# Gathering a graph layer's first 320 edge columns before the degrees are known: setup and first edge stage as one program

## The chip, the cores and the metric

The kernel runs on one core of a Trainium2 chip. The metric is the device time of one execution in microseconds (us). Each figure called a time of the kernel is the median of several executions, and the trace is of one more, profiled execution.

## The reference, cut to what matters

Four graph layers follow each other on 12,500 nodes with 64 features and 212,500 edges sorted by destination. The change touches the first layer only:

```python
deg_out = jnp.maximum(segment_sum(ones, edge_src), 1.0)
deg_in  = jnp.maximum(segment_sum(ones, edge_dst), 1.0)
w = rsqrt(deg_out)[edge_src] * rsqrt(deg_in)[edge_dst]
h_out = segment_sum(h[edge_src] * w[:, None], edge_dst)
x = layernorm(x + h_out)
```

## The kernel before, in words

The edges are laid out as 128 partitions by 1664 columns (COLS). A chunk is 64 columns (STEP), so a stage over the edges has 26 chunks (CHUNKS). Each stage of the kernel is a block of its own, closed by a barrier over all engines. Three of them matter here.

**setup_phase** counts how often each node occurs as a source. A node's number is split in a high part (98 values) and a low part (128 values). For each group of 32 columns (GRP) DVE writes two one-hot tiles in bf16, `oh_hi` (L108) and 22 of the 32 columns of `oh_lo` (L111), by comparing an iota tile in SBUF with the numbers in SBUF. ACT writes the other 10 columns of `oh_lo` as signs (L123). PE then adds up 32 products of a `oh_hi` column and a `oh_lo` column in PSUM (L138). Both one-hot tiles have two slots, so DVE and ACT work one group ahead of PE. When the 52 groups are done DVE reads the counts out (L228 to L231), SP stores them to DRAM and loads them back in node order (L184, L187), ACT and DVE turn them into 1/sqrt (L250, L236), DVE multiplies the node table x by them in seven parts (L240), and SP stores the parts as `table0` (L191). POOL only makes constants in this block.

**sum_phase** with **first_extra** is the first edge stage. POOL gathers, for each column, 128 rows of `table0` with one indirect DMA (L272), 64 of them a chunk, into one of two row slots. DVE runs 64 segmented scans a chunk, one per feature (L364), and SP stores the result to `run_sum` (L303). Before each chunk's scans DVE makes the one-hots of two groups of the destinations' histogram (L108, L111), whose products PE adds. The flags `keep` that the scans read are copied to PSUM first (L335). ACT fills two DRAM tables with zeros for later layers (L425, L431), in steps tied to that histogram. POOL's next chunk may start when the scans two chunks back are done.

**segments_phase** turns the destinations' counts into row numbers (L477 to L498). **carry_phase** (its first load is L549) and the other layers follow, and they are not changed.

The order of the work is that of the program of each engine. There is no planner.

Of the kernel before, what the change touches and what calls it, by code (L numbers as in the profile page):

```python
# [27 lines left out]
P = 128  # L28
# [4 lines left out]
STEP = 64  # L33
# [11 lines left out]
GRP = 32  # L45
GPC = STEP // GRP
OWN = GRP * 11 // 16
HI = NPAD // P
BIG = 1.0e30
# [51 lines left out]
def onehot_rows(dve, nc, ch, k, hist, made, used):  # L101
# [5 lines left out]
    cols = ds(ch * STEP + k * GRP, GRP)  # L107
    nc.vector.tensor_tensor(hist["oh_hi"][:, s, :, :], hist["iota"][:, 0:HI, :],  # L108
                            hist["hi"][:, cols].unsqueeze(1).to_broadcast([P, HI, GRP]), ALU.is_equal)
    own = hist["own"]  # L110
    nc.vector.tensor_tensor(hist["oh_lo"][:, s, :, 0:own], hist["iota"][:, :, 0:own],  # L111
                            hist["lo"][:, ds(ch * STEP + k * GRP, own)].unsqueeze(1).to_broadcast([P, P, own]),
                            ALU.is_equal).then_inc(made, 1)


def sign_rows(act, nc, g, ch, k, hist, made, used):
# [5 lines left out]
    for u in range(hist["own"], GRP):  # L122
# [5 lines left out]
def onehot_products(pe, nc, ch, k, hist, made, used, made_signs=None):  # L128
# [4 lines left out]
    for u in range(GRP):  # L133
        if u == hist["own"]:

            pe.wait_ge(made_signs, ch * GPC + k + 1)
        c0 = 0 if u < hist["own"] else P
# [17 lines left out]
def setup_phase(nc, io, g, dram):  # L155
    with ExitStack() as stack:
        m = Memory(nc, stack, "setup")
        hist = dict(oh_hi=m.sb("oh_hi", [P, 2, HI, GRP], BF16), oh_lo=m.sb("oh_lo", [P, 2, P, GRP], BF16),
                    iota=g["iota"], hi=m.sb("hi", [P, COLS], BF16), lo=m.sb("lo", [P, COLS], BF16),
                    minus_lo=m.sb("minus_lo", [P, COLS]), count=m.ps("count", [P, 512]), own=OWN)  # L160
        src = m.sb("src", [P, COLS], U32)
        part = m.sb("part", [P, COLS], U32)
        number = m.sb("number", [P, 1])
        zero = m.sb("zero", [P, 2 * P], BF16)
        counts = m.sb("counts", [P, P])
        signs = m.sb("signs", [P, P + 1])
        deg = m.sb("deg", [P, BLKS])
        root = m.sb("root", [P, BLKS])
        x = m.sb("x", [P, BLKS, FEAT])
        s_src, s_x = m.sem("src_in"), m.sem("x_in")  # L170
        s_const, s_zero, s_dve = m.sem("constants"), m.sem("zeros"), m.sem("dve")
        s_made, s_used, s_open = m.sem("onehots_made"), m.sem("onehots_used"), m.sem("count_open")
        s_all, s_counts, s_deg_out, s_deg_in = m.sem("count_done"), m.sem("counts"), m.sem("deg_out"), m.sem("deg_in")
        s_signs, s_low = m.sem("signs_made"), m.sem("low_parts")
# [33 lines left out]
        def _(dve):  # L208
# [12 lines left out]
            with dve.Fori(0, CHUNKS) as ch:  # L221
                for k in range(GPC):
                    onehot_rows(dve, nc, ch, k, hist, s_made, s_used)
# [1561 lines left out]
```

## Time and profile before

| | us |
|---|---|
| median of 3 runs (9990.54 to 10002.33) | 9996.64 |
| the profiled execution's own time | 10002.6 |
| its span, first to last instruction | 10000.8 |
| setup_phase | 0 to 400 |
| first edge stage | 400 to 2608 |
| segments_phase | 2608 to 2616.5 |

Times in the rows below are counted from the start of the span. Busy time is what an engine worked, without the waits. A group of instructions is named by its line in the kernel, its engine and operation, and the tiles that it writes and reads.

### The profile page before, as it was taken

The numbers are of one execution on the slowest core, as the hardware profiler recorded it, in microseconds if no ns is written. First come the engines' busy times: TensorE is split into PE (matmuls) and PEld (weight loads), VectorE is DVE, ScalarE is ACT, GpSimd is POOL, SyncE is SP. The second block draws the span as 40 slices with busy tenths as digits, with TensorE's granted clock in tenths as the row PEclk, the third lists the DMA queues.
The fourth block names the chain that finished last, engine by engine and source line by source line (L and its number), as shares of the span: only waits on it lengthen the run. The fifth ranks groups of instructions, "written<-read, shape, count | busy, mean of one in ns | idle before, by whom it ended". The sixth has DMA issues, their size and how long they took to land. (4 is left out here: it accounts for less than half of the span.)

```text
span 10000.8 us, 69512 instructions
## 1 busy us (share of the span) xinstructions
PE 2930.4 (29%) x13986; PEld 2186.0 (22%) x13986; DVE 4375.6 (44%) x13095; ACT 1082.0 (11%) x1706; POOL 7022.5 (70%) x7263
## 2 busy tenths in 40 slices
PE   9511111111100000000019920000023666666661
PEld 9511111111100000000003310000012444444441
DVE  4423222222413333333352222222236998989885
ACT  9400000000000000000027710000000000000000
POOL 0277777777677777777657777777757777777764
PEclk9999999999855555555559965555566776777775
DMA  0133333333212222222236632222214444444431
GB/s 16 57 103 103 103 103 103 103 103 103 84 31 67 77 66 66 66 66 66 61 105 235 221 102 52 52 60 52 52 45 141 141 138 144 132 132 142 132 105 51
DMA packets 328989, 944.75 MB, mean 94 GB/s; under 512 B 153959, under 2 KB 174571, under 8 KB 298152
## 3 DMA queue, kind: packets, MB, share of 16 engines
q0 software_dynamic: 232128, 246.24, 13.1%
q1 hardware_dynamic: 73720, 355.55, 9.4%
q10 hardware_dynamic: 23024, 341.90, 8.7%
q14 instruction: 104, 0.85, 0.0%
q8 instruction: 13, 0.21, 0.0%
HBM read 504.51 MB, written 438.68 MB: 94 GB/s over the span
## 5 line engine op out<-in xcount | busy, mean ns | idle before, releaser
L272 POOL DMA_INDIRECT edges_rows<-table,edges_idx x4992 | 4817.4, 965 | 1930.5 <-issue 1927.8
L364 DVE TENSOR_TENSOR_SCAN edges_run<-edges_keep,edges_run,edges_rows 128x64 f32 x3328 | 870.4, 336 | 3174.9 <-DMA edges_rows<-x,edges_idx 1622.2
L272 POOL DMA_INDIRECT edges_rows<-x,edges_idx x1664 | 1570.0, 944 | 532.4 <-issue 506.8
L138 PE MATMUL edges_count<-edges_oh_lo,edges_oh_hi 128*98 128x128 bf16 x1664 | 375.2, 400 | 1757.0 <-DVE edges_oh_lo L111 1757.0
L364 DVE TENSOR_TENSOR_SCAN edges_at<-edges_factors,edges_at 128x64 f32<-128x64 f32 x3432 | 844.7, 329 | 0.0
L138 PEld LDWEIGHTS edges_count<-edges_oh_lo,edges_oh_hi 128*98 128x98 bf16 x1664 | 365.8, 247 | 1766.2 <-DVE edges_oh_lo L111 1766.2
L1008 PE MATMUL edges_score<-edges_w_edge,edges_attr 128*128 128x32 f32 x416 | 93.9, 402 | 1998.2 <-DMA edges_attr<-in_e 1998.2
L1584 PE MATMUL edges_turned<-g_ident,edges_rows 128*128 128x128 f32 x1664 | 505.7, 395 | 517.4 <-DMA edges_rows<-table,edges_idx 418.7
L954 DVE TENSOR_TENSOR edges_delta<-edges_rows,edges_at 128x256 f32<-128x256 f32 x26 | 11.4, 439 | 1307.7 <-DMA edges_rows<-table,edges_idx 1307.7
L1008 PEld LDWEIGHTS edges_score<-edges_w_edge,edges_attr 128*128 128x128 f32 x416 | 90.6, 331 | 2001.6 <-issue 2001.6
L626 PE MATMUL carry_ps<-g_ident,carry_both 128*68 128x128 f32 (+1 forms) x10 | 3.0, 421 | 1705.0 <-DVE carry_rpk L572 1705.0
L1599 PE MATMUL edges_keys<-edges_w_kv,edges_weight 128*128 128x128 f32 x1664 | 399.3, 328 | 305.6 <-DVE edges_weight L1487 305.5
L1584 PEld LDWEIGHTS edges_turned<-g_ident,edges_rows 128*128 128x128 f32 x1664 | 325.3, 245 | 687.6 <-issue 462.3
L1587 PE MATMUL edges_turned<-g_ident,edges_at 128*64 128x128 f32 x3328 | 456.3, 362 | 0.0
L364 DVE TENSOR_TENSOR_SCAN edges_run<-edges_falls,edges_run,edges_rows 128x64 f32 x1664 | 437.0, 336 | 29.4 <-issue 12.6
L364 DVE TENSOR_TENSOR_SCAN edges_run<-edges_factors,edges_run 128x64 f32<-128x64 f32 x1728 | 428.8, 330 | 0.0
L1599 PEld LDWEIGHTS edges_keys<-edges_w_kv,edges_weight 128*128 128x128 f32 x1664 | 303.8, 228 | 349.7 <-DVE edges_weight L1487 317.4
L626 PEld LDWEIGHTS carry_ps<-g_ident,carry_both 128*68 128x68 f32 (+1 forms) x10 | 1.1, 152 | 1706.2 <-DVE carry_rpk L572 1706.2
L1599 PE MATMUL edges_values<-edges_w_kv,edges_weight 128*128 128x128 f32 x1664 | 372.6, 311 | 0.0
L138 PE MATMUL setup_count<-setup_oh_lo,setup_oh_hi 128*98 128x128 bf16 x1664 | 367.6, 398 | 13.3 <-DVE setup_oh_lo L111 13.3
L138 PEld LDWEIGHTS setup_count<-setup_oh_lo,setup_oh_hi 128*98 128x98 bf16 x1664 | 367.2, 247 | 13.6 <-DVE setup_oh_lo L111 13.6
L123 ACT ACTIVATE setup_oh_lo<-g_rownum,setup_minus_lo 128x128 bf16<-128x128 f32 x520 | 308.2, 1059 | 0.3
(277 smaller groups left out, 5036.4 us busy)
## 6 DMA issues: line engine op xcount, KB each, us to landing
run_softmax<-edges_run SPq DMA_DIRECT2D x52, 2304.0 KB, 8.4
at_dst<-edges_zeros ACTq DMA_DIRECT2D x26, 4224.0 KB
edges_at<-at_dst ACTq DMA_DIRECT2D x26, 4224.0 KB, 13.3
run_sum<-edges_run SPq DMA_DIRECT2D x52, 2048.0 KB, 6.7
edges_rows<-table,edges_idx POOLq DMA_INDIRECT x4992, 2.5
edges_attr<-in_e ACTq DMA_DIRECT2D x26, 2048.0 KB
weight<-edges_weight ACTq DMA_DIRECT2D x26, 2048.0 KB
edges_weight<-weight SPq DMA_DIRECT2D x26, 2048.0 KB
```

The lines of the kernel that those rows point to most:

```text
L123: last = nc.scalar.activation(hist["oh_lo"][:, s, :, u], g["rownum"][:, :], ACT.Sign, bias=hist["minus_lo"][:, ds(ch * STEP + k * GRP + u, ...
L138: last = nc.tensor.matmul(hist["count"][0:HI, c0:c0 + P], hist["oh_hi"][:, s, :, u], hist["oh_lo"][:, s, :, u], start=False, stop=False, s ...
L272: pool.indirect_dma_start(out=rows[:, slot, u, 0:width], out_offset=None, in_=table, in_offset=bass.IndirectOffsetOnAxis(ap=idx[:, slot, u ...
L364: return nc.vector.tensor_tensor_scan(out=flat[:, ds(f + rw, STEP, rw)], data0=keep, data1=dflat[:, ds(df, STEP, dw)], initial=flat[:, ds( ...
L626: last = nc.tensor.transpose(ps[0:sums, n * P:(n + 1) * P], both[:, plane, :], g["ident"][:, :])
L954: step(nc.vector.tensor_tensor(fall, rows[:, h, :, FEAT:FEAT + HEADS], at[:, h, 1:STEP + 1, :], ALU.add))
L1008: last = nc.tensor.matmul(score[:, h, k * 8 * HEADS:(k + 1) * 8 * HEADS], attr[:, h, k, :], w_edge[:, :], start=True, stop=True)
L1584: nc.tensor.matmul(out, rows[:, h, j:j + 2, :].rearrange("p a f -> p (a f)"), g["ident"][:, :], start=True, stop=False, skip_group_check=True)
L1587: last = nc.tensor.matmul(out[a * FEAT:(a + 1) * FEAT, :], at[:, h, 1 + j + a, FEAT:2 * FEAT], g["ident"][:, :], start=False, stop=a == 1, ...
L1599: last = nc.tensor.matmul(bank[:, i % 2, k * P:(k + 1) * P], weight[:, h, 4 * i + k, :], w_kv[:, part * P:(part + 1) * P], start=True, sto ...
```

## The change

The setup, the first edge stage and segments_phase become one block, first_phase, so no barrier stands between them.

POOL waits for the sources' numbers only, and then gathers the first 5 chunks (RAW, 320 columns) from the input x, unscaled, while the sources' histogram is still being made. The other 21 chunks are gathered from `table0` as before, after its seven stores. There are six row slots (RING) in place of two. The scans now work in place in these slots, and the next gather into a slot waits for the slot's store and for the chunk after it to be scanned.

The factor of each of the first 320 columns of edges is found by a table look-up on PE and DVE, two columns at a time. The counts stay in a 98x128 tile, `scale`, after 1/sqrt. For a column PE spreads the high and low parts of its 128 numbers over all partitions (`spread`), DVE compares them with the partition's rank (`match`), PE multiplies `scale` with the one-hots of the high part (`picked`), DVE masks that with the one-hots of the low part (`masked`), and PE sums over the partitions (`factor`). DVE then multiplies the gathered rows by the factors before the scans.

GRP falls from 32 to 16, so a chunk has 4 groups and ACT makes 5 of the 16 columns. The one-hots' numbers are copied to PSUM as fp32 first. The destinations' histogram is made in 13 steps of two chunks each, before the scans of chunks 6 to 18, and the row numbers before those of chunk 20. The zero fill is tied to the scans, one piece a chunk from chunk 0 on. All of it but the two histograms' loops is written out without loops.

```diff
-GRP = 32
+GRP = 16
+RAW, RING = 5, 6
+PAIRS_RAW = STEP // 2
+HIST = RAW + 1
+def chunk_numbers(dve, nc, ch, h, hist, copied, used):
+    dve.wait_ge(used, ch * GPC + 1)
+    for n, part in enumerate(("hi", "lo")):
+        nc.vector.tensor_copy(hist["numbers"][:, h, n, :], hist[part][:, ds(ch * STEP, STEP)]).then_inc(copied, 1)
+    dve.wait_ge(copied, 2 * ch + 2)
 def onehot_rows(...)
-    nc.vector.tensor_tensor(hist["oh_hi"][:, s, :, :], hist["iota"][:, 0:HI, :],
-                            hist["hi"][:, cols].unsqueeze(1).to_broadcast([P, HI, GRP]), ALU.is_equal)
+    hi, lo = hist["numbers"][:, h, 0, k * GRP:(k + 1) * GRP], hist["numbers"][:, h, 1, k * GRP:k * GRP + own]
+    nc.vector.tensor_tensor(hist["oh_hi"][:, s, :, :], hist["iota"][:, 0:HI, :],
+                            hi.unsqueeze(1).to_broadcast([P, HI, GRP]), ALU.is_equal)
...
+def raw_products(pe, nc, g, t, c, s_bc, s_match, s_pick, s_mask, s_col):
+    base = c * PAIRS_RAW
+    for n in range(PAIRS_RAW + 3):
+        if n < PAIRS_RAW:
+            if n >= 2:
+                pe.wait_ge(s_match, base + n - 1)
+            for a in range(2):
+                j = 2 * n + a
+                last = nc.tensor.matmul(t.spread[:, n % 2, a * 2 * P:(a + 1) * 2 * P],
+                                        t.identb[0:STEP, j:j + 1].to_broadcast([STEP, P]), t.turned[:, c, :],
+                                        start=True, stop=True)
+            last.then_inc(s_bc, 1)
+        if 1 <= n <= PAIRS_RAW:
+            if n >= 3:
+                pe.wait_ge(s_mask, base + n - 2)
+            pe.wait_ge(s_match, base + n)
+            nc.tensor.matmul(t.picked[:, (n - 1) % 2, 0:2 * P], t.scale[:, :], t.match[:, (n - 1) % 2, 0:2 * P],
+                             start=True, stop=True).then_inc(s_pick, 1)
+        if n >= 3:
+            pe.wait_ge(s_mask, base + n - 2)
+            for a in range(2):
+                j = 2 * (n - 3) + a
+                last = nc.tensor.matmul(t.factor[:, j:j + 1], t.masked[:, (n - 3) % 3, a * P:(a + 1) * P],
+                                        g["ones"][:, 0:1], start=True, stop=True)
+            last.then_inc(s_col, 1)
+def raw_factors(dve, nc, t, c, s_bc, s_match, s_pick, s_mask, s_col):
+    for n in range(PAIRS_RAW + 1):
...
+            nc.vector.tensor_scalar(t.match[:, n % 2, :].rearrange("p (q a e) -> p a q e", a=2, q=2),
+                                    t.spread[:, n % 2, :].rearrange("p (a q e) -> p a q e", a=2, q=2),
+                                    t.rank[:, :], None, ALU.is_equal).then_inc(s_match, 1)
...
+            nc.vector.tensor_tensor(t.masked[:, i % 3, :], t.match[:, i % 2, 2 * P:4 * P], t.picked[:, i % 2, 0:2 * P],
+                                    ALU.mult).then_inc(s_mask, 1)
+    dve.wait_ge(s_col, base + PAIRS_RAW)
 first_phase, POOL:
+            pool.wait_ge(s_src, 16)
+            for ch in range(CHUNKS):
+                k = ch % RING
+                if ch == RAW:
+                    pool.wait_ge(s_store, 16 * PARTS)
+                if ch >= RING:
+                    pool.wait_ge(s_out[k], 16 * (ch // RING))
+                    pool.wait_ge(s_scan, ch - RING + 2)
+                for u in range(STEP):
+                    pool.indirect_dma_start(out=rows[:, k, u, :], out_offset=None,
+                                            in_=io["x"] if ch < RAW else dram["table0"], ...
 DVE, after the seven parts of x are scaled:
+            for ch in range(CHUNKS):
+                if ch == HIST:
+                    segment_rows()
+                if HIST <= ch < HIST + CHUNKS // 2:
+                    for h in range(2):
+                        chunk_numbers(dve, nc, 2 * (ch - HIST) + h, h, hist, s_dnum, s_dused)
+                        for n in range(GPC):
+                            onehot_rows(dve, nc, 2 * (ch - HIST) + h, h, n, hist, GRP, s_dmade, s_dused)
...
+                if ch == HIST + CHUNKS // 2 + 1:
+                    node_rows()
+                step(nc.vector.tensor_copy(t.keep[:, ch % 2, :], g["keep"][:, ch * STEP:(ch + 1) * STEP]))
+                if ch < RAW:
+                    raw_factors(dve, nc, t, ch, *raw)
+                dve.wait_ge(s_rows[k], 16 * STEP * (ch // RING + 1))
+                if ch < RAW:
+                    step(nc.vector.tensor_tensor(rows[:, k, :, :], rows[:, k, :, :], bc(t.factor, FEAT), ALU.mult))
+                if ch:
+                    dve.wait_ge(s_scan, ch)
+                for f in range(FEAT):
+                    line = rows[:, k, :, :].rearrange("p j f -> p (j f)")[:, ds(f, STEP, FEAT)]
+                    last = nc.vector.tensor_tensor_scan(out=line, data0=t.keep[:, ch % 2, :], data1=line, ...
+                last.then_inc(s_scan, 1)
 ACT, after the histogram:
+            for ch in range(CHUNKS):
+                act.wait_ge(s_scan, ch)
...
+                act.dma_start(wide[:, ch * z:(ch + 1) * z, :], zero_row.to_broadcast([P, z, ZROWS * QROW])).then_inc(s_zeros, 16)
 program:
-        setup_phase(nc, io, g, dram)
-        sum_phase(nc, io, g, dram, "edges1", dram["table0"], first_extra)
-        segments_phase(nc, io, g, dram)
+        first_phase(nc, io, g, dram)
```

## Rows read from the trace of the kernel before

**Rows 1.** The page: busy tenths of POOL and PE's granted clock in 40 slices.

```profile
POOL 0277777777677777777657777777757777777764
PEclk9999999999855555555559965555566776777775
```

**Rows 2.** Groups of the setup: count, busy us, mean ns, idle before and releaser.

```profile
L138 PE MATMUL setup_count<-setup_oh_lo,setup_oh_hi 128*98 128x128 bf16 x1664 | 367.6, 398 | 13.3 <-DVE setup_oh_lo L111 13.3
L108 DVE TENSOR_TENSOR setup_oh_hi<-g_iota,setup_hi 128x3136 bf16<-128x3136 bf16 x52 | 93.2, 1793 | 187.3 <-PE setup_count L138 187.3
L111 DVE TENSOR_TENSOR setup_oh_lo<-g_iota,setup_lo 128x2816 bf16<-128x2816 bf16 x52 | 84.2, 1620 | 0.0
```

**Rows 3.** Timeline, start of the setup: start us, us, what, idle before.

```profile
6.37 1.03 DVE L145 TENSOR_SCALAR setup_part<-setup_src 128x1664 uint32<-128x1664 uint32 x1
...
14.93 45.33 PE L138 MATMUL setup_count<-setup_oh_lo,setup_oh_hi 128*98 128x128 bf16 x204 [13.32 <-DVE setup_oh_lo L111]
```

**Rows 4.** Timeline, end of the setup to the first gather.

```profile
382.35 0.39 PE L261 MATMUL setup_count<-setup_zero 128*98 128x256 bf16 x1
...
388.66 7.11 DVE L240 TENSOR_TENSOR setup_x<-setup_x,setup_root 128x896 f32<-128x896 f32 x7
...
404.21 1.10 POOL L272 DMA_INDIRECT edges_rows<-table,edges_idx  x1 [398.61 <-issue]
```

**Rows 5.** A gather beside a one-hot (timeline), and the later stage's gathers (page, groups).

```profile
425.18 2.28 DVE L111 TENSOR_TENSOR edges_oh_lo<-g_iota,edges_lo 128x4096 bf16<-128x4096 bf16 x1
426.38 1.90 POOL L272 DMA_INDIRECT edges_rows<-table,edges_idx  x1 [0.30 <-issue]
...
L272 POOL DMA_INDIRECT edges_rows<-x,edges_idx x1664 | 1570.0, 944 | 532.4 <-issue 506.8
```

**Rows 6.** Groups of the edge stage, 400 to 2590 us, and one chunk's scans.

```profile
L272 POOL DMA_INDIRECT edges_rows<-table,edges_idx x1664 | 1668.4, 1003 | 905.4 <-issue 905.4
L364 DVE TENSOR_TENSOR_SCAN edges_run<-edges_keep,edges_run,edges_rows 128x64 f32 x1630 | 426.3, 336 | 1525.5 <-DMA edges_rows<-table,edges_idx 1500.0 <-issue 17.2
...
492.77 17.05 DVE L364 TENSOR_TENSOR_SCAN edges_run<-edges_keep,edges_run,edges_rows 128x64 f32 x64 [61.18 <-DMA edges_rows<-table,edges_idx]
```

**Rows 7.** Timeline, end of the edge stage to carry_phase.

```profile
2581.49 2.15 DVE L364 TENSOR_TENSOR_SCAN edges_run<-edges_keep,edges_run,edges_rows 128x64 f32 x8 [58.88 <-DMA edges_rows<-table,edges_idx]
...
2597.86 2.14 DVE L364 TENSOR_TENSOR_SCAN edges_run<-edges_keep,edges_run,edges_rows 128x64 f32 x8 [0.20 <-issue]
...
2616.53 0.33 SPq L549 DMA_DIRECT2D carry_end<-run_sum  x1
```

**Rows 8.** Groups, one instruction each: a copy from PSUM, a bf16 matmul.

```profile
L228 DVE COPY setup_signs<-setup_count 98x128 f32<-98x128 f32 x1 | 0.3, 294 | 10.9 <-PE setup_count L261 10.9
...
L445 PE MATMUL edges_count<-edges_zero 128*98 128x128 bf16 x1 | 0.3, 285 | 0.0
```

**Rows 9.** Later stages: DVE with one operand in PSUM, and a gather beside it.

```profile
L1487 DVE TENSOR_TENSOR edges_weight<-edges_turned,edges_weight 128x512 f32<-128x512 f32 x208 | 142.3, 684 | 127.2 <-PE edges_turned L1587 122.4 <-DVE edges_cut L1481 3.0
...
7431.07 0.88 DVE L1198 TENSOR_TENSOR nodes_y<-nodes_out,nodes_b 128x128 f32<-128x128 f32 x4
7431.15 0.94 POOL L645 DMA_INDIRECT nodes_acc<-run_sum,g_lastrow  x1 [0.30 <-issue]
```

**Rows 10.** Timeline of PE, fp32: one column, transposes, 128 columns at both levels.

```profile
2610.33 0.50 PEld L508 LDWEIGHTS segments_total<-segments_upto,g_below 128*128 128x128 f32 x2 [77.58 <-DVE segments_upto L479]
...
2653.11 1.76 PE L720 MATMUL nodes_turned<-g_ident,nodes_x 128*128 128x128 f32 x7 [24.01 <-DVE nodes_x L687]
...
8024.65 0.64 PE L1599 MATMUL edges_values<-edges_w_kv,edges_weight 128*128 128x128 f32 x2
8025.08 0.64 PE L1599 MATMUL edges_keys<-edges_w_kv,edges_weight 128*128 128x128 f32 x2
...
8031.45 0.39 PE L1599 MATMUL edges_keys<-edges_w_kv,edges_weight 128*128 128x128 f32 x2
8031.67 0.39 PE L1599 MATMUL edges_values<-edges_w_kv,edges_weight 128*128 128x128 f32 x2
```

More of the change, by code:

```diff
@@ L176, in setup_phase @@
+        s_rows = [m.sem(f"rows{k}") for k in range(RING)]
+        s_out = [m.sem(f"out{k}") for k in range(RING)]
+        raw = s_bc, s_match, s_pick, s_mask, s_col
         block = stack.enter_context(nc.Block())
+        store = dram["run_sum"].rearrange("(p j) f -> p j f", p=P)
         @block.sync
         def _(sp):
-            sp.dma_start(src[:, :], io["src"][:, 0:COLS]).then_inc(s_src, 16)
-            sp.dma_start(x[:, :, :], io["x"].rearrange("(p b) f -> p b f", p=P)).then_inc(s_x, 16)
+            sp.dma_start(t.src[:, :], io["src"][:, 0:COLS]).then_inc(s_src, 16)
+            sp.dma_start(x[:, :, :], node_view(io["x"])).then_inc(s_x, 16)
@@ L225, in _ @@
+            with dve.Fori(0, CHUNKS // 2) as c:
+                for h in range(2):
+                    chunk_numbers(dve, nc, 2 * c + h, h, hist, s_num, s_used)
+                    for k in range(GPC):
+                        onehot_rows(dve, nc, 2 * c + h, h, k, hist, OWN, s_made, s_used)
             dve.wait_ge(s_all, 1)
-            step(nc.vector.tensor_copy(signs[0:HI, 1:P + 1], hist["count"][0:HI, P:2 * P]))
-            step(nc.vector.tensor_scalar(signs[0:HI, 0:1], signs[0:HI, P:P + 1], -1.0, None, ALU.mult))
@@ L230, in _ @@
[L230 to L231 removed]
+            step(nc.vector.tensor_copy(t.signs[0:HI, 1:P + 1], hist["count"][0:HI, P:2 * P]))
+            step(nc.vector.tensor_scalar(t.signs[0:HI, 0:1], t.signs[0:HI, P:P + 1], -1.0, None, ALU.mult))
+            step(nc.vector.tensor_tensor(t.counts[0:HI, :], t.signs[0:HI, 1:P + 1], t.signs[0:HI, 0:P], ALU.subtract))
@@ L252, in _ @@
+            act.wait_ge(s_zeros, 16 * (CHUNKS + 1))
         @block.tensor
         def _(pe):
-            pe.wait_ge(s_zero, 1)
-            nc.tensor.matmul(hist["count"][0:HI, 0:2 * P], zero[:, 0:HI], zero[:, :], start=True, stop=False,
+            pe.wait_ge(s_low, 1)
+            for c in range(RAW):
+                if c >= 2:
+                    pe.wait_ge(s_turned, c - 1)
+                for a, part in enumerate(("hi", "lo")):
+                    last = nc.tensor.matmul(t.spread[0:STEP, c % 2, a * P:(a + 1) * P], hist[part][:, c * STEP:(c + 1) * STEP],
+                                            t.identb[:, :], start=True, stop=True)
+                last.then_inc(s_turn, 1)
@@ L257, in _ @@
+            nc.tensor.matmul(hist["count"][0:HI, 0:2 * P], t.zero[:, 0:HI], t.zero[:, :], start=True, stop=False,
                              skip_group_check=True)
```

350 lines of the change are left out of this document (184 added, 166 removed).

## The prediction

> **What bounds the kernel now.** I read the page's slices first: in the first of them (250 us each) POOL does nothing, and from the third on it is some three quarters busy [rows 1]. So I went to the groups of instructions stage by stage, and to the timeline at the stages' seams. The front of the kernel is two stretches in a row: a setup of 404 us that PE's histogram sets, and a stage that POOL's 1664 gathers set.
>
> The setup: PE's 1664 products take 367.6 us, 14.14 us a chunk; DVE's one-hots need 93.2 + 84.2 us of that time and DVE waits 187.3 us for PE [rows 2]. It starts at 14.93 us, its last product ends near 382, the scaled table is made by 395.8, and the first gather starts at 404.21 [rows 3, 4].
>
> The stage: a gather takes 944 ns and 506.8 / 1664 = 0.30 us pass to the next, 1.248 us together, in the later stage that has no one-hots. Beside a bf16 one-hot it takes 1.90 us [rows 5]. Over the first stage the mean is 1003 ns, 59 ns more, which is 98 us for 1664 gathers; POOL waits for nothing but its own issue, and DVE 1500 us for rows [rows 6]. So 1664 x 1.248 = 2077 us of gathering and 98 us of contention take POOL from 404 to 2579. After the last rows come eight loops of eight scans, from 2581.49 to 2600.0, and the store, the barriers and segments_phase until carry_phase starts at 2616.53 [rows 7].
>
> **The sum.** I follow the path to 2616.53 in the new order.
>
> 1. Start of the histogram. The new turning of five chunks (10 small matmuls, 5 PSUM copies, each round about 0.5 us by a copy of 294 ns and a matmul of 285, the two partly side by side [rows 8]) and two small tiles put about 3.3 us ahead of the first product.
>
> 2. Pace of the histogram. PE still has 32 products per 32 columns: 14.14 us a chunk. DVE now compares bf16 with fp32 from PSUM. The trace has no such mix. Its nearest rows are fp32: seven multiplies of 896 elements in SBUF in 7.11 us and four of 128 with an operand in PSUM in 0.88 us, so 1.016 and 0.22 us from start to start: 1.04 ns an element and 0.09 us fixed; the 684 ns of a single one of 512 with PSUM are 0.15 us and the same 1.04 ns [rows 4, 9]. A group is 98x16 + 128x11 = 2976 elements, 3.1 us, plus 0.2 us fixed after overlap and 0.1 us of waiting: 3.4 us, with 0.4 us of number copies a chunk 14.0 us. That is level with PE's 14.14. With two slots a late group isn't caught up, so I add 0.3 us a chunk, 8 us in all (ends: 0, as PE hides it; 26 x 1.5 = 39 if the fixed parts don't overlap). Last product: 382 + 3.3 + 8 = 393.5.
> The row from PSUM, 294 ns for 128 elements, is level with the 0.15 + 128 x 1.04 ns = 0.28 us of that line [rows 8], so I charge PSUM nothing. The Trainium skill (VectorE: DVE Perf Modes, the section on the TRN2 errata) charges 120 cycles in place of 58 for a PSUM source; by that estimate eight one-hots a chunk would cost 26 x 8 x 65 ns = 13 us more, and the sum would be 9670. The measurement goes against it.
>
> 3. Table. From the last product to the scaled x were 13.4 us (382.4 to 395.8). The 1/sqrt of the count tile lies in the shadow of the counts' trip to DRAM. Then the flags: a cast, a compare over 1663, small steps, 3.6 us at 1.04 ns an element and less. DVE begins the first factors at D = 393.5 + 13.4 + 3.6 = 410.5. POOL by then has done its 320 gathers: from 6.4 (the numbers' load has landed when DVE splits them [rows 3]) 399.4 us, plus at most 12 us beside DVE's splitting and the scaling of x. The new zero fill, 4.2 MB in the midst of the table's stores, may delay chunk 5 by some 10 us. All that is hidden as long as step 4 is the later one.
>
> 4. The factors. Per pair of columns DVE compares 512 (0.69 us) and masks 256 (0.42 us), about 1.0 us after overlap. PE has two bf16 matmuls of 256 columns, one fp32 of 256 and two fp32 of one column. The trace has fp32 matmuls of 128 columns at both levels of the clock: 2 x 0.43 us a piece at 1.2 GHz would be 256 columns, 2 x 0.22 at 2.4 (from starts 8024.65 to 8025.08 and 8031.45 to 8031.67) [rows 10]. bf16 needs a quarter of the fp32 time, 0.21 us low (0.84 ns a column, worked out below, against 3.4). One column costs the loading of the weights twice: 0.25 each in 0.50 [rows 10]. At the low level: 2 x 0.21 + 0.86 + 2 x 0.50 = 2.28 us a pair; at the high level half of it, 1.14, and with the handshakes beside DVE's 1.0 some 1.25 us.
> Which level? The page says full clock until slice 11 [rows 1]. But the seven transposes at 2653 take 0.25 us each, in a stretch said to be at full clock, where the 8031 row has 0.11, and the histogram's closing matmul of 256 bf16 columns took 0.39 us where the edge stage's of 128 took 0.285 [rows 10, 4, 8]: 0.84 ns a column, which is 1.2 GHz. So 368 us of unbroken products did not bring the high clock, and the records of the front don't show it. In the factors PE streams 1.28 of 2.28 us; in the histogram 0.107 of 0.22. I take the low level.
> A raw chunk on DVE is then R = 32 x 2.28 + 1.5 (last pair) + 4.4 (scaling 4096 elements) + 17.05 (64 scans [rows 6]) + 0.3 = 96.2 us.
>
> 5. The stall of POOL. Chunk 5 is gathered at once. Chunk 6 needs chunks 0 and 1 scanned: D + 2R = 603. With R over 80 us each of chunks 7, 8, 9 waits for the next raw chunk, chunk 9 starts at D + 5R = 891.5, and from there DVE has 34 us of one-hots and 17 us of scans per chunk against POOL's 79.9: POOL sets the pace again. The one-hots read one operand from PSUM in the plain mode, so gathers aren't held up. Nearest row: beside the PSUM operand's L1198 a gather takes 0.94 us [rows 9]. Seventeen chunks: 891.5 + 17 x 79.9 = 2249.8.
> What the contention rule is matters here. The gather of 1.90 us was held by a compare of two SBUF tiles [rows 5]. The Trainium skill (SBUF — State Buffer, "Who interferes with whom") has it that such an instruction contends with GpSimd's reads, yet infers that it doesn't hold up descriptors. Were that so, moving the numbers to PSUM would give nothing, and 98 us of the gain would be missing.
>
> 6. Queues and moved steps. SP's queue keeps the seven table stores first and then the 26 chunk stores, each waiting for its scans; its 27 loads of indices are gone, since the gathers read the numbers already in SBUF. The store of a slot has five chunks to land before its slot is asked for. ACT's queue now holds the zero pieces behind waits on the scans; behind them wait only the destinations' counts, after chunk 19, needed for chunk 20 at the earliest, with DVE idle some 28 us a chunk: cost nothing. The loops written out save DVE 0.2 us each; what fetching their code costs no row of a written-out DVE stretch this long shows, and POOL's written-out gathers later run at the same 1.25 us, so I take nothing, and 20 us as the upper end.
>
> 7. Tail: landing 1.3, scans 17.05 without loop gaps (before 18.5), then 8 us of store and barrier as before; segments_phase's 8.5 us are gone, its steps done beside gathers. Carry starts at 2276.
>
> Gain: 2616.5 - 2276 = 340 us. The profiled execution took 10002.6 us, 6 us over the median; I apply the gain to the median: 9996.6 - 340 = **9657 us**. The layers behind are unchanged. Of the gain 398 us is the start of POOL, 98 the contention, some 10 segments and loops; given back are about 165 us of stall.
>
> **Rivals.**
> - *High clock in the factors.* R = 32 x 1.25 + 23 = 63 us, under 80, so POOL waits only for chunk 6, D + 2R = 536.5, then 20 x 79.9: 2134.5; carry at 2161, gain 456: **9541 us**. For it: in the later stage sustained fp32 work brought the high level within some 6 us [rows 10]. Against it: step 4's share. The Trainium skill (TensorE: Matmul & The Clock Gate, "What's actually happening") says that activity releases the throttle; by that the factors should run at 2.4 GHz. Chance 0.28.
> - *The handshake is serial.* If each pair takes 3.5 us (spread, match, pick, mask, sum in a row less a little overlap), R = 134, D + 5R = 1080.5, carry at 2465: **9846 us**. Against it: two and three slots. Chance 0.09.
> - *The new one-hots hold the gathers after all*, so that the change doesn't do what it moves the numbers for. A one-hot of 2.28 us holds a gather by 0.96 us, some 0.47 of its time with the others like it [rows 5]. 104 groups of 4.1 us beside the gathers of the stage cost 200 us, and those of the sources' histogram delay chunk 5 by 28 us beyond the factors: **9885 us**. Chance 0.07.
> - *Slower than before: DVE becomes the histogram's bound.* If the mix of bf16 and fp32 from PSUM ran under half rate, 2.24 ns an element, a group would take 7.0 us. The sources' histogram would last 359 us longer, and a chunk with two destination chunks 85 us, 5.4 over POOL's, 13 times: gain 340 - 359 - 70: **10086 us**. It decides from 6.6 us a group on. Against it: 1.04 ns an element with a PSUM operand [rows 9]. Chance 0.03.
>
> **The numbers.** Low clock 0.50, high 0.28, serial 0.09, gathers held 0.07, slower 0.03, and 0.03 for a mix. A measurement of this kernel tells 0.2% (20 us) from no change; all cases but the fourth rival lie far beyond: faster 0.96, same 0.01, slower 0.03. The range takes in the first two and what lies between, with 10 us under the high clock, and goes up to 9790 for pairs of up to 3.1 us (5 x 32 x 0.8 = 130 us): 9530 to 9790. The low clock's own range is 9630 to 9720.
>
> **What would show it.** The first gather near 6.5 us; one-hots near 1.8 us with gathers beside them at 0.94; the last source product near 393; spread matmuls 0.21 us and pairs 2.28 us apart; chunk 6's first gather near 603 and chunk 9's near 891; carry_phase's first load near 2276. Pairs at 1.25 us and one stall alone mean the high clock; gathers at 1.9 us the held port; one-hots of 3 us the last rival.

## The result, and the profile after

| | before | after |
|---|---|---|
| median, us | 9997.81 (9990.54 to 10002.33, 4 runs) | 9673.01 (9671.55 to 9674.39, 4 runs) |
| the profiled execution | 10002.6 | 9671.55 |
| its span | 10000.8 | 9669.7 |
| first load of carry_phase starts at | 2616.5 | 2294.2 |

The changed kernel takes 0.9676 of the time [0.9659, 0.9693]: 324.8 us less, where 340 were forecast. By the profiled executions the gain is 331.0 us, of which 322.3 are there when carry_phase begins, and 8.7 come behind it, in the last layer.

The timeline of the changed kernel: the first gather, the first product, one group of the sources' histogram with the copies of the next chunk, the closing product, and the scaling of x. Columns: start us, us, engine, line, operation; in brackets the engine's idle time before it.

```profile
5.39 2.02 POOL L321 DMA_INDIRECT first_rows<-in_x,first_src  x1 [1.49 <-DMA first_src<-in_src]
...
16.96 0.79 PE L149 MATMUL first_count<-first_oh_lo,first_oh_hi 128*98 128x128 bf16 x2 [3.77 <-DVE first_oh_lo L123]
...
381.45 1.79 DVE L121 TENSOR_TENSOR first_oh_hi<-first_iota,first_flags 128x1568 bf16<-128x1568 bf16 x1 [0.44 <-PE first_count L149]
383.15 1.62 DVE L123 TENSOR_TENSOR first_oh_lo<-first_iota,first_flags 128x1408 bf16<-128x1408 bf16 x1
385.31 0.23 DVE L110 CAST first_flags<-first_hi 128x64 f32 x1 [0.54 <-PE first_count L149]
...
400.82 0.23 DVE L110 CAST first_flags<-first_hi 128x64 f32 x1 [0.55 <-PE first_count L149]
...
419.76 0.39 PE L505 MATMUL first_count<-first_zero 128*98 128x256 bf16 x1
...
426.15 4.10 DVE L373 TENSOR_TENSOR first_x<-first_x,first_root 128x896 f32<-128x896 f32 x4
```

POOL starts where it was expected, 399 us sooner than before [rows 4]. The one-hots have the forecast length: 1.79 + 1.62 = 3.41 us a group, against 3.4. But a chunk lasts 400.82 - 385.31 = 15.51 us, not 14.44, and the closing product is at 419.76, not 393.5.

The same timeline in the first raw chunk (one pair of columns from `spread` to `spread`), and at the first scaling and the chunks that POOL had to wait for:

```profile
436.79 1.41 DVE L243 TENSOR_SCALAR first_match<-first_spread,first_rank 128x512 f32<-128x512 f32 x2
...
442.77 0.61 PE L214 MATMUL first_spread<-first_turned,first_identb 64*128 64x256 bf16 x2
443.30 1.22 PE L222 MATMUL first_picked<-first_match,first_scale 128*128 128x256 f32 x2
443.41 0.75 DVE L243 TENSOR_SCALAR first_match<-first_spread,first_rank 128x512 f32<-128x512 f32 x1 [0.76 <-PE first_spread L214]
443.89 1.19 PEld L228 LDWEIGHTS first_column<-g_ones,first_masked 128*128 128x128 f32 x4
445.10 0.61 PE L214 MATMUL first_spread<-first_turned,first_identb 64*128 64x256 bf16 x2
445.49 0.94 POOL L321 DMA_INDIRECT first_rows<-table,first_src  x1 [38.40 <-DMA table<-first_x]
...
511.62 4.42 DVE L443 TENSOR_TENSOR first_rows<-first_rows,first_column 128x4096 f32<-128x4096 f32 x1 [1.93 <-PE first_column L228]
...
607.41 15.58 DVE L448 TENSOR_TENSOR_SCAN first_rows<-first_flags,first_rows 128x64 f32<-128x64 f32 x64
623.74 0.94 POOL L321 DMA_INDIRECT first_rows<-table,first_src  x1 [98.66 <-DVE first_rows L448]
718.75 0.94 POOL L321 DMA_INDIRECT first_rows<-table,first_src  x1 [15.43 <-DVE first_rows L448]
813.78 0.94 POOL L321 DMA_INDIRECT first_rows<-table,first_src  x1 [15.44 <-DVE first_rows L448]
908.80 0.95 POOL L321 DMA_INDIRECT first_rows<-table,first_src  x1 [15.43 <-DVE first_rows L448]
```

A pair comes every 2.33 us, by PE's pace at 1.2 GHz, and a raw chunk every 95.0 us (718.75 to 813.78). Chunks 6 to 9 each wait for a raw chunk's scans, and after 908.80 nothing holds POOL up until the end of the stage:

```profile
2271.21 15.58 DVE L448 TENSOR_TENSOR_SCAN first_rows<-first_flags,first_rows 128x64 f32<-128x64 f32 x64 [64.17 <-DMA first_rows<-table,first_src]
2286.81 0.33 SPq L294 DMA_DIRECT2D run_sum<-first_rows  x1
2294.20 0.34 SPq L660 DMA_DIRECT2D carry_end<-run_sum  x1
```

Last, the groups of POOL's gathers in the changed kernel, up to 2700 us (count, busy us, mean ns, idle before and its releasers), to be held against the 1003 ns of [rows 6]:

```profile
L321 POOL DMA_INDIRECT first_rows<-table,first_src x1344 | 1271.2, 946 | 591.4 <-issue 408.0 <-DVE first_rows L448 145.0 <-DMA table<-first_x 38.4
L321 POOL DMA_INDIRECT first_rows<-in_x,first_src x320 | 304.5, 952 | 98.7 <-issue 97.2 <-DMA first_src<-in_src 1.5
```

POOL's waits for slots are 145.0 us in four pieces; the 38.4 us for the table lie in the shadow of the factors, since chunk 6 could not have begun before 623.7 anyway. So the whole path up to carry_phase is D (when DVE begins the factors), five raw chunks of length R, and 17 chunks of gathers.

### The profile page after: what moved, and what is told of

Same layout as the page of the kernel before. It is cut to its first block and busy times, and to the rows that moved or that the text cites. A ratio compares the mean times of both kernels' runs of the same rounds, so it can differ in the third digit from the quotient of the medians.

```text
span 9669.7 us, 68825 instructions
## 1 busy us (share of the span) xinstructions
PE 3370.1 (35%) x15276; PEld 2494.8 (26%) x15276; DVE 4936.4 (51%) x13712; ACT 1090.1 (11%) x1707; POOL 6926.2 (72%) x7263
## 5 line engine op out<-in xcount | busy, mean ns | idle before, releaser
L530 POOL DMA_INDIRECT edges_rows<-table,edges_idx x3328 | 3149.3, 946 | 1020.8 <-issue 1019.9
L321 POOL DMA_INDIRECT first_rows<-table,first_src x1344 | 1271.2, 946 | 591.4 <-issue 408.0
L622 DVE TENSOR_TENSOR_SCAN edges_run<-edges_keep,edges_run,edges_rows 128x64 f32 x1664 | 434.9, 335 | 1648.7 <-DMA edges_rows<-x,edges_idx 1622.2
L149 PE MATMUL first_count<-first_oh_lo,first_oh_hi 128*98 128x128 bf16 x3328 | 813.8, 420 | 389.6 <-DVE first_oh_lo L123 386.0
L149 PEld LDWEIGHTS first_count<-first_oh_lo,first_oh_hi 128*98 128x98 bf16 x3328 | 771.2, 260 | 431.9 <-DVE first_oh_lo L123 429.9
L448 DVE TENSOR_TENSOR_SCAN first_rows<-first_flags,first_rows 128x64 f32<-128x64 f32 x1664 | 401.6, 324 | 605.1 <-DMA first_rows<-table,first_src 379.0
L622 DVE TENSOR_TENSOR_SCAN edges_run<-edges_falls,edges_run,edges_rows 128x64 f32 x1664 | 436.8, 335 | 29.4 <-issue 12.4
L123 DVE TENSOR_TENSOR first_oh_lo<-first_iota,first_flags 128x1408 bf16<-128x1408 bf16 (+1 forms) x208 | 405.2, 1948 | 0.0
L121 DVE TENSOR_TENSOR first_oh_hi<-first_iota,first_flags 128x1568 bf16<-128x1568 bf16 x208 | 371.4, 1786 | 43.7 <-PE first_count L149 41.9
```

The lines of the kernel that those rows point to most:

```text
L149: last = nc.tensor.matmul(hist["count"][0:HI, c0:c0 + P], hist["oh_hi"][:, s, :, u], hist["oh_lo"][:, s, :, u], start=False, stop=False, s ...
L321: pool.indirect_dma_start(out=rows[:, k, u, :], out_offset=None, in_=io["x"] if ch < RAW else dram["table0"], in_offset=bass.IndirectOffse ...
L448: last = nc.vector.tensor_tensor_scan(out=line, data0=t.keep[:, ch % 2, :], data1=line, initial=rows[:, (ch - 1) % RING, STEP - 1, f:f + 1 ...
L530: pool.indirect_dma_start(out=rows[:, slot, u, 0:width], out_offset=None, in_=table, in_offset=bass.IndirectOffsetOnAxis(ap=idx[:, slot, u ...
L622: return nc.vector.tensor_tensor_scan(out=flat[:, ds(f + rw, STEP, rw)], data0=keep, data1=dflat[:, ds(df, STEP, dw)], initial=flat[:, ds( ...
```

## The experiments

The theory is that path. It has these terms, each of which one or two runs change alone: the pace of the histogram, R with its clock, the number of slots, and the undisturbed gathers. "Before" and "after" name the two kernels; each run was timed beside the kernel before, whose medians were 9995 to 10003 us, so a difference of less than some 8 us between runs timed apart says nothing. A run's interval is that of its ratio.

**1. Smaller groups alone, in the kernel before.** `-GRP = 32` / `+GRP = 16`.

> The kernel before with groups of 16 columns in place of 32 and nothing else; the one-hots stay bf16 in SBUF and DVE keeps a large reserve. Theory (each handover between DVE, ACT and PE costs PE about 0.2 us, and twice as many are made): the sources' histogram goes from 14.14 to about 14.6 to 15.0 us a chunk, the setup gets 12 to 24 us longer, total 10010 to 10025 us. Rival (what slowed the histogram of the changed kernel is DVE's number copies and its operand in PSUM): 14.1 us a chunk as before, total unchanged within 5 us.

9975.56 us, ratio 0.9974 [0.9963, 0.9985]. The timeline, DVE in the setup:

```profile
340.11 0.97 DVE L108 TENSOR_TENSOR setup_oh_hi<-g_iota,setup_hi 128x1568 bf16<-128x1568 bf16 x1 [1.86 <-PE setup_count L138]
341.01 0.99 DVE L111 TENSOR_TENSOR setup_oh_lo<-g_iota,setup_lo 128x1408 bf16<-128x1408 bf16 x1
343.87 0.98 DVE L108 TENSOR_TENSOR setup_oh_hi<-g_iota,setup_hi 128x1568 bf16<-128x1568 bf16 x1 [1.87 <-PE setup_count L138]
```

DVE waits 1.87 us of each 3.76 for PE, and ACT, which makes the other 5 columns, some 0.6 us, so neither is the bound, and yet a chunk takes 4 x 3.76 = 15.04 us in place of 14.14. The products of 50 to 350 us, in this run and in the kernel before (count; shortest, median and longest in ns; first and last start):

```profile
L138 PE MATMUL setup_count<-setup_oh_lo,setup_oh_hi x1278: 411/416/416, 49.8 to 349.9; 128*98 128x128 bf16 x183
L138 PE MATMUL setup_count<-setup_oh_lo,setup_oh_hi x1361: 393/398/402, 49.7 to 349.9; 128*98 128x128 bf16 x195
```

In the same 300 us there are 1278 products and not 1361: one every 0.235 us and not every 0.221. From 200 to 216 us their starts, read in steps of 0.01 us, lie 0.23 to 0.24 us apart throughout, at the changes of slot too (0.21 to 0.23 in the kernel before). So the theory's handovers cost PE nothing that shows; each product got slower. What the edit changes for a product is the layout of the one-hot tiles: the elements of a column lie 32 bytes apart in place of 64. That this stride is the cause is argued, no run changes it alone. The 0.90 us a chunk are most of what the forecast of the pace missed.

The total went the other way than expected. The setup's closing product comes 21 us later (403.7 against 382.35), but the gathers beside the shorter one-hots took 974 ns in the mean against 1003 [rows 6], 48 us less over the stage.

**2 and 3. The gathers and where the numbers lie.** In the kernel before the one-hots' numbers are copied to PSUM as fp32, chunk by chunk as the changed kernel does it, with groups of 32 still:

```diff
+        nc.vector.tensor_copy(hist["numbers"][:, h, n, :], hist[part][:, ds(ch * STEP, STEP)]).then_inc(copied, 1)
...
-                            hist["hi"][:, cols].unsqueeze(1).to_broadcast([P, HI, GRP]), ALU.is_equal)
+                            hi.unsqueeze(1).to_broadcast([P, HI, GRP]), ALU.is_equal)
```

In the changed kernel they are fp32 in SBUF:

```diff
-        self.numbers = self.flags[:, 0:4 * STEP].rearrange("p (h n j) -> p h n j", h=2, n=2)
+        self.numbers = m.sb("numbers", [P, 2, 2, STEP])
```

> The kernel before with the one-hots' numbers first copied to PSUM as fp32, groups of 32. Theory (a compare with one operand in PSUM never holds a gather): gathers of the first edge stage at a mean of 944 to 950 ns in place of 1003, the stage some 95 us shorter, the setup 368 to 385 us long, total about 9905 to 9920 us. Rival (the gathers are held by DVE's writes or by how long DVE is busy): mean still 1000 ns or more, total 9997 or longer since DVE's one-hots take twice as long.

> The changed kernel with the fp32 numbers of the one-hots in SBUF in place of PSUM, so that DVE's compare has two operands in SBUF but runs in the plain mode at one element a cycle. Theory (two SBUF operands hold the gathers, as the multiplies of two fp32 tiles do): gathers beside one-hots take up to 1.9 us, the first 320 gathers end only near 600 us, each chunk beside two destination chunks takes 80 + 15 us, total 9673 + 150 to 230, so 9820 to 9900 us. Rival (only the fast bf16 mode holds them): gathers at 946 ns, total 9673.

Before with PSUM: 9919.69 us, ratio 0.9915 [0.9899, 0.9932]; its copies make the setup's closing product 9 us later (391.28). After with SBUF: 9852.18 us, ratio 0.9849 [0.9829, 0.9869], 179 us more than the changed kernel. The groups of the gathers, first of the one and then of the other:

```profile
L278 POOL DMA_INDIRECT edges_rows<-table,edges_idx x1664 | 1575.5, 947 | 913.8 <-issue 913.8
```

```profile
L321 POOL DMA_INDIRECT first_rows<-table,first_src x1344 | 1448.4, 1078 | 443.7 <-issue 408.6 <-DVE first_rows L448 35.1
L321 POOL DMA_INDIRECT first_rows<-in_x,first_src x320 | 452.0, 1412 | 98.7 <-issue 97.2 <-DMA first_src<-in_src 1.4
```

The one-hots of run 3 take the same 1.79 and 1.62 us as those from PSUM. Only the memory of one operand differs, and a gather beside them goes from 952 to 1412 ns. The Trainium skill (SBUF — State Buffer, "Who interferes with whom") has a two-operand instruction contend with GpSimd's reads of SBUF, and infers that it doesn't stall the writing of descriptors. These two runs agree with the first: the gather, whose row numbers lie in SBUF, is held. Whether the reading of them or the writing of descriptors is held, they don't tell, so the inference stays open; what the prediction drew from it, that moving the numbers would then give nothing, doesn't follow.

**4. No factors.** The changed kernel without `raw_products`, `raw_factors` and the multiply of the first 320 columns, which stay unscaled.

> The changed kernel without the factors: PE's and DVE's look-up and the multiply of the first 320 columns are left out, so those columns are summed unscaled. Theory (POOL's stall between chunk 5 and chunk 9 is wholly that of the factors): POOL waits only for the table, chunk 5 starts near 445 and the rest without a gap, the last rows come near 445 + 21 x 79.9 = 2123 in place of 2271, total 9673 - 147 = 9526 us. Rival (the table's stores or the slots' stores would hold POOL by themselves): a stall of more than 20 us stays after chunk 5, total 9550 or more.

9532.58 us, ratio 0.953 [0.951, 0.9549]. POOL's waits in the first stage, from the view of waits (us, times, longest):

```profile
POOL first_rows L321 <- issue: 506.4, 1662, 0.3
POOL first_rows L321 <- DMA table<-first_x: 38.0, 1, 38.0
```

The look-up costs 140.4 us, which are the waits for slots (145.0) and no more.

**5 to 7. Slots, copies and raw chunks.**

```diff
 a_ring7:   RAW, RING = 5, 7
 a_ring7c:  RAW, RING = 5, 7, and in chunk_numbers:
-    dve.wait_ge(used, ch * GPC + 1)
 a_raw4:    RAW, RING = 4, 6
```

> The changed kernel with 7 row slots in place of 6. Theory (POOL stalls because a gather into a slot waits for scans that the factors hold up, 95 us a raw chunk): one chunk more is gathered before the first such wait, chunk 6 starts near 525 at once, chunk 7 near 624, chunk 10 (in place of 9) near 909, and the end comes one chunk of gathers earlier: 9673 - 80 = 9593 us. Rival (POOL is held by the store of the slots or by DVE itself, whose scans are then late anyway): less than 20 us gained, 9655 us or more.

> As the last, and the copies of the one-hots' numbers to PSUM no longer wait for PE's last group but only for DVE itself. Theory (0.53 us a chunk of the sources' histogram is PE waiting behind these copies): the histogram goes from 15.51 to about 15.1 us a chunk, 26 x 0.4 = 10 us less before the factors start, 9583 us. Rival (the copies' place doesn't matter, the handover sets the pace): as a_ring7 within 3 us.

> The changed kernel with 4 raw chunks in place of 5, 6 slots. Theory (with R = 95 us a raw chunk the fifth costs more on DVE than it saves on POOL): POOL idles from 326 to the table at 445, but chunk 8 starts when chunk 3 is scanned, near 814, chunk 9 follows at once near 894 in place of 909, total 9658 us. Rival (POOL's start is what counts, so one chunk less gathered early costs 80 us): 9750 us.

9593.21 us, ratio 0.9597 [0.9581, 0.9613]; 9580.59, 0.9584 [0.9568, 0.96]; 9658.92, 0.9662 [0.9646, 0.9678]. Each time lies within 3 us of its expectation. With a seventh slot the same four waits come a chunk of 80 us later, so one chunk more is gathered before they end. The fifth raw chunk costs more than it saves: with four of them carry_phase begins at 2278.5 and not at 2294.2, and the kernel is 14 us faster. Without the copies' wait a chunk of the histogram takes 15.05 us (344.15 to 359.20), which is run 1's 15.04: the copies had added the other 0.47 us. DVE's timeline in a_ring7c has no wait ahead of the copies any more:

```profile
344.15 0.22 DVE L109 CAST first_flags<-first_hi 128x64 f32 x1
344.27 0.22 DVE L109 CAST first_flags<-first_lo 128x64 f32 x1
344.67 1.79 DVE L120 TENSOR_TENSOR first_oh_hi<-first_iota,first_flags 128x1568 bf16<-128x1568 bf16 x1 [0.18 <-PE first_count L148]
```

**8. More work for PE in the factors.** Two added matmuls a pair into an unused bank of PSUM; nothing reads them.

```diff
             last.then_inc(s_bc, 1)
+            for _ in range(2):
+                nc.tensor.matmul(t.extra[:, :], t.identb[:, :], t.hist["lo"][:, 0:512], start=True, stop=True)
```

> The changed kernel with two more bf16 matmuls of 512 columns a pair of columns in the factors, into a PSUM bank that nobody reads. Theory (PE sets the pair's 2.33 us, at 1.2 GHz whatever it does there): the pair takes 2.33 + 2 x 0.43 = 3.2 us, R = 122 us, chunk 9 starts 135 us later, total near 9810 us. Rival (with more columns streamed the clock rises to 2.4 GHz): the pair takes 1.5 to 1.8 us, R near 75 us, chunk 6 is the only one to wait, total near 9610 us. Second rival (the pair's time is the chain of waits between PE and DVE, not PE's work): less than 0.4 us a pair more, total under 9740 us.

9621.54 us, ratio 0.9624 [0.9605, 0.9643]: 51 us less than the changed kernel (46 of them at the start of carry_phase), and the theory fell. PE's timeline in this run:

```profile
441.54 1.04 PE L220 MATMUL first_extra<-first_lo,first_identb 128*128 128x512 bf16 x2
442.37 1.06 PE L225 MATMUL first_picked<-first_match,first_scale 128*128 128x256 f32 x2
443.22 0.60 PE L231 MATMUL first_column<-g_ones,first_masked 128*128 128x1 f32 x4
443.75 0.39 PE L215 MATMUL first_spread<-first_turned,first_identb 64*128 64x256 bf16 x2
444.08 0.60 PE L220 MATMUL first_extra<-first_lo,first_identb 128*128 128x512 bf16 x2
444.52 0.59 PE L225 MATMUL first_picked<-first_match,first_scale 128*128 128x256 f32 x2
```

At about 443 us all of PE's durations fall to some 0.6 of what they were: the two levels of the clock. A pair then takes 1.63 us, added work included (starts of L220 at 444.08 and 445.71), against 2.33 without it. The windows of the same run show where the level goes (busy us and count of PE, PEld, DVE, ACT, POOL; PE's granted clock; DMA share; GB/s):

```profile
443.00:488.00 45.00, 45.00 (x277) 33.40 (x276) 32.07 (x55) 0.00 (x0) 32.27 (x35) 1.00 0.17 41
495.00:600.00 105.00, 91.43 (x300) 61.22 (x301) 49.72 (x129) 0.00 (x0) 22.66 (x25) 0.50 0.19 70
606.00:612.00 6.00, 0.00 (x0) 0.00 (x0) 5.96 (x21) 0.00 (x0) 0.00 (x0) 0.50 0.00 0
681.00:750.00 69.00, 52.36 (x305) 37.60 (x305) 52.91 (x130) 0.00 (x0) 52.21 (x56) 0.84 0.37 120
```

The granted clock of 1.00 says nothing by itself this early: the same view gives 1.00 for 423 to 443 us, where the durations are those of 1.2 GHz. The high level up to 488 is read from the durations, the low one from both. The raw chunks took, from one scaling to the next, 111.5 us (491.3 to 602.8, nearly all at 1.2 GHz), 73.8, 74.4 and 74.7 us. With R under 80 only chunk 6 has to wait.

**9 and 10. The three gains together, and the gaps filled.** a_r7cfeed has seven slots, no wait ahead of the copies, and the matmuls of run 8. a_r7cfeedhold adds

```diff
             last.then_inc(s_col, 1)
+    if c < RAW - 1:
+        for _ in range(60):
+            nc.tensor.matmul(t.extra[:, :], t.identb[:, :], t.hist["lo"][:, 0:512], start=True, stop=True)
```

> The changed kernel with three edits together: a seventh slot in the ring of gathered chunks, the copies of the histogram's numbers without their wait for TensorE, and the two added 512-column matmuls a pair. Theory (what is left is POOL's waits for slots, and the three edits act on different terms of it): the run with the first two edits had 65.1 us of such waits in 9580.6 us; with the added matmuls the factors' start at 425 us and two raw chunks of 186 us together (measured with the added matmuls alone: 54.5 and 111.5 us and the second one's scans) give chunk 7 its slot at 611, which POOL asks for at 594, and nothing after that: waits of 17 us in place of 65, so 9532 us, 9525 to 9540. Rival (the added matmuls gained their 51 us in some other way than through those waits, so that the gains add up): 9580.6 - 51 = 9530 would look the same in time, but the waits would stay at 65; rival 2 (two of the edits collide, the clock not rising from another start): over 9575 us.

> As the kernel before it, with 60 more 512-column matmuls into the unused bank after each of the first four raw chunks, while VectorE scales and scans for 20 us and TensorE otherwise stands still. They leave nothing out and add nothing to the result. Theory (TensorE's standing still in that gap is what lets the clock fall, which cost the second raw chunk 111.5 us against 74.7 for a later one): the second chunk takes about 75 us, chunk 7 has its slot before POOL asks for it, the waits for slots are 0 and the time is 9515 us, 9508 to 9522. Rival (the clock falls for another reason, whatever is streamed in the gap): the 60 matmuls take 26 to 31 us at the low clock, up to 11 us more than the gap, the second chunk takes 120 us and the time is 9540 us or more.

The first took 9528.97 us (9527.53 to 9533.34), ratio 0.9534 [0.9518, 0.955], with one wait for a slot:

```profile
POOL first_rows L323 <- DMA table<-first_x: 27.1, 1, 27.1
POOL first_rows L323 <- DVE first_rows L450: 13.1, 1, 13.1
```

The wait has the size of the theory's 17 us, but not its place, and that is in part luck. The theory had chunk 7 wait behind a slow second raw chunk; here the second took 71.1 us, the third 115.2 us at 1.2 GHz (granted clock 0.50), and chunk 8 waited for it, until 686.8. The first rival's time, 9530, can't be told from the theory's, but its waits of 65 us are gone. The run is 144 us faster than the changed kernel, and level with the run that has no factors at all (but has the copies' wait).

The second took 9533.66 us, ratio 0.9541 [0.9521, 0.9561], and its four runs spread from 9517.31 to 9559.65; neither theory nor rival gave that. DVE's scalings in its profile:

```profile
520.42 4.42 DVE L448 TENSOR_TENSOR first_rows<-first_rows,first_column 128x4096 f32<-128x4096 f32 x1 [1.93 <-PE first_column L230]
588.95 4.42 DVE L448 TENSOR_TENSOR first_rows<-first_rows,first_column 128x4096 f32<-128x4096 f32 x1 [0.81 <-PE first_column L230]
663.24 4.42 DVE L448 TENSOR_TENSOR first_rows<-first_rows,first_column 128x4096 f32<-128x4096 f32 x1 [0.81 <-PE first_column L230]
```

Once the high level was there it stayed (68.5, 74.3, 74.7 and 74.9 us a chunk), but the first raw chunk ran at the low one: the added pairs took 1.04 us until past 506, where in run 9 the same instructions took 0.60 from 432.5 on, and chunk 7 waited 16.2 us for it. So this profile fits the gap's being one cause of the fall, and shows that the moment of the rise isn't set by the kernel's instructions alone.

**11. Added matmuls in the histogram.** After each group of the sources' histogram of the changed kernel (6 slots), one into the unused bank:

```diff
+                    nc.tensor.matmul(t.extra[:, :], t.identb[:, :], t.iota[:, 0:512 // GRP, :], start=True, stop=True)
```

> The changed kernel, ring of 6, with one 512-column matmul into an unused bank after each group of the sources' histogram (104 of them, results unused). Theory (there as among the factors, streaming more columns raises the clock to 2.4 GHz): the products no longer set the pace of a group, which falls from 3.76 us to VectorE's 3.5, the last product comes up to 25 us sooner and the first raw chunk begins at the high clock: 9600 to 9660 us. Rival (the clock stays at 1.2 GHz, since strided products take most of the time all the same): each matmul costs 0.44 us of TensorE's time, on which the pace hangs, 46 us in all, and the time is 9719 us, 9705 to 9730.

9703.83 us, ratio 0.9708 [0.9692, 0.9724]: 31 us more than the changed kernel. The rival was right in kind. PE's added matmuls (timeline), and all 104 of them:

```profile
441.44 0.60 PE L506 MATMUL first_extra<-first_iota,first_identb 128*128 128x512 bf16 x1
445.61 0.61 PE L506 MATMUL first_extra<-first_iota,first_identb 128*128 128x512 bf16 x1
L506 PE MATMUL first_extra<-first_iota,first_identb x104: 605/608/609, 20.9 to 449.8; 128*128 128x512 bf16 x104
```

A single one at 0.61 us is the low level's: in run 8 two of this shape took 1.04 us at the low level and 0.60 at the high one. No product became quicker; their starts stayed 0.23 to 0.24 us apart. Each added matmul put 0.40 us between two groups, 41 us in all. Some 12 came back, since a group takes 4.16 us at the change of chunk too, where the copies had cost 0.47 us more. So the last product came 30 us later.

**12. The gap ahead of the factors filled too.** As run 10, with 30 more of the added matmuls between the last product and the wait for `scale`.

> The last kernel (seven slots, two added matmuls a pair, 60 more in each gap) with 30 more 512-column matmuls on TensorE between the last product of the sources' histogram and the factors, about 13 us in which it otherwise stands still. The kernel before it began its first raw chunk at the low clock and got the high one only after 506 us, while the same instructions without the matmuls in the gaps got it at 432; its times spread from 9517 to 9560. Theory (the rise comes soon after streaming begins, if nothing breaks it off, so that an earlier start fixes its moment): the first raw chunk takes about 60 us in every run, chunk 7 has its slot before POOL asks for it, the waits for slots are 0, and all runs lie at 9505 to 9525. Rival (the moment of the rise varies from run to run whatever the kernel streams ahead of it): the runs spread as before, over more than 25 us, with a median at 9515 to 9545.

9533.05 us, ratio 0.9548 [0.9535, 0.9561]; its five runs took 9523.79, 9531.79, 9556.43, 9533.05 and 9564.23. The profiled one, the quickest, had the first raw chunk at the high level and the fourth at the low one, 115.2 us long, and one wait of 7.9 us for a slot behind it:

```profile
625.41 4.42 DVE L448 TENSOR_TENSOR first_rows<-first_rows,first_column 128x4096 f32<-128x4096 f32 x1 [0.81 <-PE first_column L230]
740.56 4.42 DVE L448 TENSOR_TENSOR first_rows<-first_rows,first_column 128x4096 f32<-128x4096 f32 x1 [1.93 <-PE first_column L230]
```

The rival was right: filled gaps don't fix the level, which fell here after a filled one, and the spread stays at 40 us. What moves it is open, and so is where its longer executions lose their time, since they have no profile. Run 9 is the one to keep: as fast in the median, and steady.

## Why the prediction was right, and where it was off

The forecast of 9657 us was 16 us low, the right case was the likeliest one, and the range held. By its steps:

*Step 1, start of the histogram.* 3.3 us forecast, 2.0 measured (14.93 to 16.96).

*Step 2, pace of the histogram: the term that was mis-sized.* The cost of the one-hots was right (3.41 us against 3.4), and so was charging PSUM nothing: the compare with numbers in SBUF takes the same 1.79 us (run 3). What was wrong is that PE's 14.14 us a chunk was carried over to groups of 16, with 0.3 us added for late groups. From first to last product it was (419.76 - 16.96) / 26 = 15.49 us. Of the 1.35 us over 14.14, 0.90 are the products themselves, 0.235 us each in groups of 16 and not 0.221 (run 1), and 0.47 the copies, which waited for a slot before they began (run 6); DVE's late groups cost nothing that shows. D moved from 410.5 to 436.8.

*Step 3, the table.* From the last product to D 17.0 us were forecast and 17.0 measured. The wait of 38.4 us for the table was hidden, as said.

*Step 4, the factors.* 2.28 us a pair forecast, 2.33 measured; the low clock was the right choice, and it came out of durations and not of the page's row of the granted clock, which shows full speed there in this trace too. R was 95.0 against 96.2: the scans written out take 15.58 us, not the 17.05 of the loop (and 11.9 in the first chunk, where they start from a constant). What this step had wrong is not in the sum but in its second rival: the high level was nearer than its reasoning had it. Run 8 reached it with two more matmuls of 512 columns a pair. The Trainium skill (TensorE: Matmul & The Clock Gate, "What's actually happening") says that activity releases the throttle. Run 8 agrees (2.33 to 1.63 us a pair); the histogram doesn't: PE is busy for 399.5 of the 404 us from 16 to 420, at the low level, and matmuls added there leave it so (run 11).

*Step 5, the stall.* The four waits are there. Chunk 9 begins at 908.8 against 891.5: D is 26.3 us later, and the five raw chunks took 908.8 - 436.8 = 472.0 us and not 481. Seventeen chunks took 80 us each, as forecast, and no gather was held up (946 ns), which runs 2 and 3 show to be PSUM's doing. The price of the contention, 98 us in the prediction, is borne out by run 2: 947 ns against 1003.

*Steps 6 and 7.* No cost of moved queue work or of code shows: runs 5 to 7 add up to within 3 us. The tail from the last chunk's gathers to carry_phase was 2 us shorter than forecast. Carry_phase began at 2294.2 against 2276: 17.3 from chunk 9's start, 2.8 from the 17 chunks, less 1.9.

*Beyond the steps.* "The layers behind are unchanged" misses 8.7 us. The last part, from the third carry's first load to the end, took 2692.8, 2691.2 and 2691.7 us in the profiles of before and of runs 1 and 2, and 2681.8 to 2684.7 in all those of the changed kernel and its variants. Some 5 us of it is POOL's longest issue gap there, 9.8 us against 4.5; no run asks why. These unforecast 8.7 us hide half of the 18.2 us by which carry_phase began late, so that the total is only 16 us off is in part luck. The gain of the medians, 324.8, is less than the 331.0 of the profiled executions, since that of before lies 4.8 us over its median and that of after 1.5 under.

The serial-handshake rival (9846) and the one-hot rivals (9885, 10086) didn't occur; run 3, in which the gathers were held, took 9852, close to the price given to that rival.

## What to carry to other kernels

When a batch is made smaller, its tiles' layout changes too, and the bound engine's own instructions may get slower (0.221 to 0.235 us here). So measure the smaller batch alone before its pace is carried over, and look at the distances between starts before a loss is put down to handovers; the same run may gain elsewhere, as the gathers did here. Before a stage is judged by PE's pace, find out from durations of a known shape which level of the clock it has, and try whether more streaming raises it. Where POOL gathers beside DVE's compares, put one of a compare's two operands in PSUM.

## What the runs showed that I had not expected

- Added, useless matmuls made the kernel 51 us faster (run 8), by moving PE from 1.2 to 2.4 GHz within 7 us of the factors' start. The same shape added to strided products left them at 1.2 GHz and cost 31 us (run 11).
- The same instructions met the high level at 432 us in one run and after 506 in another (runs 9 and 10), and with gaps filled the times of one kernel spread over 40 us, against 6 us without.
- The same products took 6% longer each in groups of 16 than in groups of 32, evenly and with no loss at a change of slot (run 1).
- Compares of a bf16 with an fp32 tile, both in SBUF (1.79 us for 1568 elements), hold the gathers more than compares of two bf16 tiles did (0.97 us): beside the destinations' one-hots 1344 x (1078 - 946) ns = 177 us were lost in run 3, where the kernel before lost 98 us [rows 6].
